# Cross attention: the high and low parts of queries and keys made on 128 partitions and folded into the stacks by DMA, with two residual tiles

## The chip, the cores and the metric

The kernel runs on one core of a Trainium2 chip. TensorE (PE) multiplies matrices into PSUM, VectorE (DVE), ScalarE (ACT) and GpSimd (POOL) work element by element, and SyncE (SP) issues all the DMAs spoken of here. The metric is the time of one execution on the device in microseconds (us); the median of three runs stands for a kernel.

## The reference, cut to what matters

Three residual layers follow each other: self attention, cross attention, feed forward. The change touches the second alone.

```
x1 = x  + self_attention(layernorm(x))
x2 = x1 + cross_attention(layernorm(x1), ctx, mask)      # x: [8, 512, 512], ctx: [8, 512, 512]
out = x2 + feed_forward(layernorm(x2))

# cross_attention(q, k = v = ctx): 16 heads of 32
qh, kh, vh = heads(q @ Wq + bq), heads(k @ Wk + bk), heads(v @ Wv + bv)
scores = einsum('bhqd,bhkd->bhqk', qh, kh) / sqrt(32)
scores = where(mask == 0, -1e9, scores)
return merge(softmax(scores) @ vh) @ Wo + bo
```

## The kernel before, in words

Cross attention takes the 8 batch elements one after the other: the first and the last are written out, elements 1 to 6 are one hardware loop. An element has four groups g = 0 to 3 of four heads each; the 128 rows of a group are 4 heads of 32. Float32 accuracy comes from splitting every operand into a high part and the small rest, the low part. A stack `qs` or `ks` holds for each head the blocks (high, low, high) or (high, high, low) on 3 x 32 partitions, then a row for the mask's bias and a row for the maxima, so that one matmul over 97 or 98 rows makes the whole product.

In group g TensorE interleaves, in a written order: the turn of the row maxima (`turn_max`, L1467, a group's first matmul; its start is called T below), the 12 matmuls of the K projection of the next group (L1401 to L1403), the 16 key scores of this group (`k_steps`, L1448) with their exponentials on ScalarE (`exps`, L1647), the values and sums (L1479 and L1485), the 16 query scores of the next group (L1462) with their row maxima on VectorE (L1802), the Q projection of the group after the next, and the "pieces" (V projections, output projections). In g=2 the next element's x and ctx are turned as well. The projections share the two PSUM banks of `p_work`; a table `USE` gives the order in which they are taken, and a bank is free when its reader has counted up `work_read`.

At a group's start VectorE runs, in program order: `low_q` (L1784, four subtractions on 32 partitions, for the next group's Q, made out of a copy `q_all`), in g=3 the four instructions of `mask_rows` for the next element (L1751 to L1758), `divide` of the previous group (`RECIPROCAL` L1810 and the product L1812), and `low_k` (L1794, four instructions on 32 partitions, which read the K projection in PSUM). The values of the new group may not overwrite `p_out` before `divide` has read it: L1479 waits for `y_made`. ScalarE runs `keep_max` (L1655), `high_k` of heads 0 and 1 (L1633), the exponentials 0 and 1, `high_k` of heads 2 and 3, then the exponentials 2 to 7. SyncE copies the finished high block to its second place, one DMA for Q (`repeat_q`) and one for K (`repeat_k`), both L1266, writes the maxima's row (L1277) and the bias row (L1260), and moves the residual `res`, four tiles that are loaded together (L1282) and stored one by one (L1286). GpSimd adds biases: `keep_v` (L1348) and `res_bias` (L1353).

## Time and profile before

| quantity | value |
|---|---|
| runs | 2919.45, 2919.59, 2926.48 us, median 2919.59 |
| profiled execution | 2916.41 us, its span 2914.7 us |
| granted TensorE clock, mean | 0.969 |
| busy share of the span | PE 90%, VectorE 64%, PE weight loads 60%, ScalarE 43%, GpSimd 10% |
| TensorE lines with the most idle time in the span | L1448, 51.4 us, and L1462, 29.2 us |

Cross attention lies between 1183 and 2321 us of the span, about 133.5 us an element; self attention lies ahead of it, feed forward behind. The shares are means over the three layers; a line's idle time is that of the engine just ahead of its instructions.

### The profile page before, as it was taken

To read this page: it belongs to the slowest core of one execution; us is meant where nothing else is said; L and a number is where in the kernel's file an instruction comes from. 1 tells how busy PE (TensorE), PEld (TensorE's weight loads), DVE (VectorE), ACT (ScalarE), POOL (GpSimd) and SP (SyncE) were. 2 spreads that over 40 slices of the span, in tenths; PEclk is the share of its full clock that TensorE was granted. 3 is DMA by queue.
4 is the path that set the end of the run, shared out by engine and by line. 5 is a ranking of instruction groups with operands and counts; after the bars stand their busy time and mean duration, and the time that the engine had idled before them with its cause. 6 is when DMAs were issued, how large, how long until landed. Compare 5 with 4: busy or idle time off the path is not lost. (4 is left out here: it accounts for less than half of the span.)

```text
span 2914.7 us, 43042 instructions
## 1 busy us (share of the span) xinstructions
PE 2637.0 (90%) x15344; PEld 1747.3 (60%) x15344; DVE 1856.9 (64%) x2680; ACT 1241.3 (43%) x2216; POOL 305.1 (10%) x465
## 2 busy tenths in 40 slices
PE   7989999999999997688989989898989689999999
PEld 5666666666666664444545545454555278888887
DVE  5776667676666764566877787877777363333332
ACT  4454444444444533245555455555555232222221
POOL 1111212121111111101010000001010000000000
PEclk8999999999999998799999999999999899999999
DMA  3111111111111111311111111111111230010000
GB/s 120 30 52 41 48 45 45 44 45 44 45 45 45 45 30 37 123 44 34 55 55 62 44 51 44 51 44 47 47 47 27 78 117 29 29 33 29 32 33 19
DMA packets 62726, 140.93 MB, mean 48 GB/s; under 512 B 9352, under 2 KB 10376, under 8 KB 57480
## 3 DMA queue, kind: packets, MB, share of 16 engines
q1 hardware_dynamic: 62592, 138.97, 16.1%
q8 instruction: 105, 1.72, 0.2%
q14 instruction: 29, 0.24, 0.0%
HBM read 71.05 MB, written 25.17 MB: 33 GB/s over the span
## 5 line engine op out<-in xcount | busy, mean ns | idle before, releaser
L1802 DVE TENSOR_REDUCE xa_negmax<-xa_p_query 128x1 f32<-128x512 f32 x512 | 343.1, 687 | 177.0 <-PE xa_p_query L1462 171.3
L1647 ACT ACTIVATE xa_prob<-xa_p_key,xa_m_scale 128x512 f32<-128x512 f32 x512 | 335.6, 686 | 186.4 <-PE xa_p_key L1448 180.8
L904 DVE TENSOR_REDUCE sa_negmax<-sa_p_query 128x1 f32<-128x384 f32 (+3 forms) x384 | 226.7, 599 | 219.0 <-PE sa_p_query L487 218.0
L1448 PE MATMUL xa_p_key<-xa_qs,xa_ks 98*128 98x512 f32 x512 | 208.3, 438 | 51.4 <-ACT xa_prob L1647 48.5
L1462 PE MATMUL xa_p_query<-xa_ks,xa_qs 97*128 97x512 f32 x512 | 227.4, 449 | 29.2 <-DVE xa_negmax L1802 26.3
L1462 PEld LDWEIGHTS xa_p_query<-xa_ks,xa_qs 97*128 97x128 f32 x512 | 97.2, 191 | 188.0 <-DVE xa_negmax L1802 146.1
L2232 DVE SCALAR_TENSOR_TENSOR ff_h<-ff_pu,ff_silu 128x512 f32<-128x512 f32 x96 | 66.4, 691 | 210.0 <-ACT ff_silu L2154 209.7
L1448 PEld LDWEIGHTS xa_p_key<-xa_qs,xa_ks 98*128 98x128 f32 x512 | 96.1, 194 | 152.7 <-ACT xa_prob L1647 126.2
L2154 ACT ACTIVATE ff_silu<-ff_pg 128x512 f32<-128x512 f32 x96 | 57.3, 597 | 293.5 <-PE ff_pu L2104 293.5
L479 PE MATMUL sa_p_query<-sa_ks,sa_qs 96*128 96x256 f32 (+2 forms) x512 | 167.7, 371 | 5.9 <-issue 2.2
L461 PE MATMUL sa_p_key<-sa_qs,sa_ks 97*128 97x256 f32 (+2 forms) x512 | 139.0, 363 | 18.2 <-ACT sa_prob_even L759 11.3
L2117 PE MATMUL ff_pd<-ff_wd,ff_hh 128*128 128x512 f32 x384 | 154.4, 402 | 0.0
L2104 PE MATMUL ff_pu<-ff_xh,ff_wu 128*128 128x512 f32 x384 | 152.5, 397 | 0.0
L2104 PE MATMUL ff_pg<-ff_xh,ff_wg 128*128 128x512 f32 x384 | 152.5, 397 | 0.0
L1479 PE MATMUL xa_p_out<-xa_prob,xa_v 128*32 128x512 f32 x1024 | 141.4, 624 | 11.9 <-DVE xa_y L1812 4.1
L2104 PE MATMUL ff_pg<-ff_xl,ff_wg 128*128 128x512 f32 x384 | 152.1, 396 | 0.0
L2104 PE MATMUL ff_pu<-ff_xl,ff_wu 128*128 128x512 f32 x384 | 152.0, 396 | 0.0
L2117 PE MATMUL ff_pd<-ff_wd,ff_hl 128*128 128x512 f32 x384 | 151.4, 394 | 0.0
L1485 PE MATMUL xa_p_sum<-xa_prob,xa_ones 128*32 128x512 f32 x1024 | 146.6, 647 | 0.0
L461 PEld LDWEIGHTS sa_p_key<-sa_qs,sa_ks 97*128 97x128 f32 x512 | 80.3, 191 | 94.8 <-issue 55.0
L766 ACT ACTIVATE sa_zh<-sa_y 128x512 fp32r<-128x512 f32 x32 | 20.2, 632 | 269.8 <-DVE sa_y L936 269.8
L421 PE MATMUL sa_p_work<-sa_xh,sa_w_k_hi 128*128 128x512 f32 x256 | 106.8, 417 | 18.8 <-ACT sa_ka L717 18.2
(225 smaller groups left out, 5800.9 us busy)
## 6 DMA issues: line engine op xcount, KB each, us to landing
sa_rows<-in_x SPq DMA_DIRECT2D x8, 1024.0 KB, 6.7
sa_qs<-sa_qs SPq DMA_DIRECT2D x32, 256.0 KB, 2.9
sa_ks<-sa_ks SPq DMA_DIRECT2D x32, 256.0 KB, 2.9
sa_res<-in_x SPq DMA_DIRECT2D x8, 1024.0 KB, 5.4
x<-sa_res SPq DMA_DIRECT2D x32, 256.0 KB, 3.3
xa_rows<-x SPq DMA_DIRECT2D x8, 1024.0 KB, 5.6
xa_v_next<-in_ctx SPq DMA_DIRECT2D x8, 1024.0 KB, 5.4
xa_qs<-xa_qs SPq DMA_DIRECT2D x32, 256.0 KB, 2.9
```

The costliest lines, as they stand in the source:

```text
L421: pe.matmul(out, lhs_hi(k), rhs_hi(k), start=(k == 0), stop=False)
L461: mm = pe.matmul(p_key[:, n % 2, i * WIDE:i * WIDE + SEQ - start], ks[0:ROWS, slot, h, kt * P:(kt + 1) * P], qs[0:ROWS, slot, h, start:SEQ ...
L479: pe.matmul(out, qs[0:MAX_ROW, slot, h, qt * P:(qt + 1) * P], ks[0:MAX_ROW, slot, h, 0:stop], start=(i == 0), stop=False, skip_group_check ...
L904: dve.tensor_reduce(dst, src, AX_X, ALU.max, negate=True).then_inc(s["max_made"], 1)
L1448: pe.matmul(p_key[:, n % 2, :], ks[0:ROWS, slot, h, kt * P:(kt + 1) * P], qs[0:ROWS, slot, h, :], start=True, stop=True).then_inc(s["key_s ...
L1462: pe.matmul(p_query[:, n % 2, :], qs[0:MAX_ROW, slot, h, qt * P:(qt + 1) * P], ks[0:MAX_ROW, slot, h, :], start=True, stop=True).then_inc( ...
L1479: pe.matmul(p_out[h * HEAD:(h + 1) * HEAD, :], v[:, kt, g * P + h * HEAD:g * P + (h + 1) * HEAD], prob[:, (GROUP * kt + h) % P_RING, :], s ...
L1485: mm = pe.matmul(p_sum[h * HEAD:(h + 1) * HEAD, :], ones[:, :], prob[:, (GROUP * kt + h) % P_RING, :], start=(kt == 0), stop=(kt == TT - 1))
L1647: act.activation(prob[:, n % P_RING, :], p_key[:, n % 2, :], ACT.Exp, scale=m_scale[:, 0:1]).then_inc(s["exp_made"], 1)
L1802: dve.tensor_reduce(negmax[:, h, qt:qt + 1], p_query[:, n % 2, :], AX_X, ALU.max, negate=True)\
L2104: mm = pe.matmul(bank[:, m % 2, :], w[:, k, m * P:(m + 1) * P], part[:, k, :], start=(k == 0 and part is xh), stop=(k == KT - 1 and part i ...
L2117: mm = pe.matmul(pd[:, t % 2, :], part[:, m, t * P:(t + 1) * P], wd[:, m, :], start=(m == 0 and part is hh), stop=(m == HT - 1 and part is ...
```

## The change

1. High and low parts are made on all 128 partitions of a group at once: `high_q` and `high_k` are one ScalarE instruction each from PSUM into `qk_hi`, `low_q` and `low_k` one VectorE instruction each from PSUM into `qk_lo`. `keep_q` and `q_all` are gone, and the bank of Q is freed by `low_q`.
2. Three DMAs (`place_q`, `place_k`) fold each 128 x 512 tile into the 32 partitions x 4 heads of a stack block: the high part into two blocks, the low part into one. The columns of Wq and Wk are permuted accordingly when they are split at the start (`high_w`, `low_w`, the latter 16 instructions of 128 columns for each), and each bias column comes in four DMAs.
3. On VectorE `low_k` stands first in a group, then `mask_rows` (g=3) and `divide`; `low_q` stands behind the twelfth row maximum of the group before. On ScalarE all of `high_k` stands ahead of the exponentials.
4. `res` has two tiles instead of four, loaded, biased and stored one by one.
5. The bias row is placed once an element for each slot, and the mask is worked on in place; the weights are staged in other tiles.

```diff
-        res = a.sb("res", [P, TT, DIM])
+        res = a.sb("res", [P, RES_RING, DIM])
...
-        q_all = a.sb("q_all", [P, SEQ])
+        qk_hi = a.sb("qk_hi", [P, 2, SEQ], F32R)
+        qk_lo = a.sb("qk_lo", [P, 2, SEQ], F32R)
...
-        staged = [v[:, :, :], res[:, :, :], prob[:, 0:GROUP, :], prob[:, GROUP:P_RING, :]]
+        staged = [v[:, :, :], prob[:, 0:GROUP, :], prob[:, GROUP:P_RING, :], v[:, :, :]]
...
-                def twice(raw, block, b, c, made, done):
-                    slot = c % SLOTS
-                    sp.wait_ge(s[made], GROUP * (GROUPS * b + c + 1))
-                    sp.dma_start(raw[block * HEAD:(block + 1) * HEAD, slot, :, :], raw[0:HEAD, slot, :, :]).then_inc(done[slot], DMA)
...
+                def place_q(b, c):
+                    t, slot = GROUPS * b + c, c % SLOTS
+                    sp.wait_ge(s["q_hi"], t + 1)
+                    for block in (0, 2):
+                        sp.dma_start(qs_raw[block * HEAD:(block + 1) * HEAD, slot, :, :], qk_hi[:, 0, :].bitcast(F32)).then_inc(q_placed[slot], DMA)
+                    taken(sp, use_group(b, c, "q"))
+                    sp.dma_start(qs_raw[HEAD:2 * HEAD, slot, :, :], qk_lo[:, 0, :].bitcast(F32)).then_inc(q_placed[slot], DMA)
+                def place_k(b, c):
+                    t, slot = GROUPS * b + c, c % SLOTS
+                    sp.wait_ge(s["k_hi"], t + 1)
+                    for block in (0, 1):
+                        sp.dma_start(ks_raw[block * HEAD:(block + 1) * HEAD, slot, :, :], qk_hi[:, 1, :].bitcast(F32)).then_inc(k_placed[slot], DMA)
+                    taken(sp, use_group(b, c, "k"))
+                    sp.dma_start(ks_raw[2 * HEAD:3 * HEAD, slot, :, :], qk_lo[:, 1, :].bitcast(F32)).then_inc(k_placed[slot], DMA)
...
-                def load_res(b):
-                    at_least(sp, s["res_stored"], DMA * TT * b)
-                    sp.dma_start(res[:, :, :], element(x1_v, b)).then_inc(s["res_loaded"], DMA)
+                def load_res(b, t):
+                    at_least(sp, res_stored[t % RES_RING], DMA * res_fills(b, t))
+                    sp.dma_start(res[:, t % RES_RING, :], token_tile(x1_v, b, t)).then_inc(res_loaded[t % RES_RING], DMA)
                 def store(b, t):
                     taken(sp, use_out(b, t))
-                    sp.dma_start(token_tile(x2_v, b, t), res[:, t, :]).then_inc(s["res_stored"], DMA)
+                    sp.dma_start(token_tile(x2_v, b, t), res[:, t % RES_RING, :]).then_inc(res_stored[t % RES_RING], DMA)
...
                         if not last or g < GROUPS - 1:
-                            repeat_k(*later(b, g + 1))
-                            place_bias(*later(b, g + 1))
+                            place_k(*later(b, g + 1))
+                        if g == GROUPS - 1 and not last:
+                            place_bias(b + 1, 0)
+                        if g == 0 and not first:
+                            place_bias(b, 1)
...
+                        if g == 1 and not first:
+                            store(b - 1, 0)
+                            load_res(b - 1, 2)
+                            store(b - 1, 1)
+                            load_res(b - 1, 3)
                         if g == 2:
                             if not first:
-                                for t in range(TT):
-                                    store(b - 1, t)
-                            load_res(b)
+                                store(b - 1, 2)
+                                store(b - 1, 3)
+                            load_res(b, 0)
+                            load_res(b, 1)
...
-                def res_bias(b):
-                    pool.wait_ge(s["res_loaded"], DMA * (b + 1))
-                    for t in range(TT):
-                        pool.tensor_tensor(res[:, t, :], res[:, t, :], bo_b[:, :], ALU.add).then_inc(s["res_ready"], 1)
+                def res_bias(b, t):
+                    pool.wait_ge(res_loaded[t % RES_RING], DMA * (res_fills(b, t) + 1))
+                    pool.tensor_tensor(res[:, t % RES_RING, :], res[:, t % RES_RING, :], bo_b[:, :], ALU.add).then_inc(s["res_ready"], 1)
...
+                    if not first:
+                        res_bias(b - 1, 2)
+                        res_bias(b - 1, 3)
+                    res_bias(b, 0)
+                    res_bias(b, 1)
...
-                        pe.wait_ge(s["q_lo"], t + 1)
-                        taken(pe, use_group(b, c, "k"))
-                        pe.wait_ge(q_twice[slot], DMA * stack_fills(b, c))
-                        pe.wait_ge(k_twice[slot], DMA * stack_fills(b, c))
-                        pe.wait_ge(bias_placed[slot], DMA * stack_fills(b, c))
+                        pe.wait_ge(q_placed[slot], PLACES * DMA * stack_fills(b, c))
+                        pe.wait_ge(k_placed[slot], PLACES * DMA * stack_fills(b, c))
+                        pe.wait_ge(bias_placed[slot], DMA * (b + 1))
                         at_least(pe, s["max_kept"], t)
...
-                def keep_q(b, c):
-                    place = use_group(b, c, "q")
-                    filled(act, place)
-                    at_least(act, s["q_lo"], GROUPS * b + c)
-                    act.activation(q_all[:, :], p_work[:, place[0], :], ACT.Identity, bias=bq_c[:, c:c + 1]).then_inc(work_read[place[0]], 1)
                 def high_q(b, c):
-                    t, slot = GROUPS * b + c, c % SLOTS
-                    taken(act, use_group(b, c, "q"))
-                    at_least(act, s["key_scores"], STEPS * (t - 1))
-                    for h in range(GROUP):
-                        act.activation(qs[0:HEAD, slot, h, :], q_all[h * HEAD:(h + 1) * HEAD, :], ACT.Copy).then_inc(s["q_hi"], 1)
-                def high_k(b, c, *heads):
-                    t, slot, place = GROUPS * b + c, c % SLOTS, use_group(b, c, "k")
+                    t, place = GROUPS * b + c, use_group(b, c, "q")
                     filled(act, place)
                     at_least(act, s["key_scores"], STEPS * (t - 1))
-                    for h in heads:
-                        rows_h = slice(h * HEAD, (h + 1) * HEAD)
-                        act.activation(ks[0:HEAD, slot, h, :], p_work[rows_h, place[0], :], ACT.Identity, bias=bk_c[rows_h, c:c + 1])\
-                            .then_inc(s["k_hi"], 1)
+                    if c or not first_of(b):
+                        prev = before(b, c)
+                        act.wait_ge(q_placed[prev[1] % SLOTS], PLACES * DMA * stack_fills(*prev))
+                    act.activation(qk_hi[:, 0, :], p_work[:, place[0], :], ACT.Identity, bias=bq_c[:, c:c + 1]).then_inc(s["q_hi"], 1)
+                def high_k(b, c):
+                    t, place = GROUPS * b + c, use_group(b, c, "k")
+                    filled(act, place)
+                    at_least(act, s["key_scores"], STEPS * (t - 1))
+                    if c or not first_of(b):
+                        prev = before(b, c)
+                        act.wait_ge(k_placed[prev[1] % SLOTS], PLACES * DMA * stack_fills(*prev))
+                    act.activation(qk_hi[:, 1, :], p_work[:, place[0], :], ACT.Identity, bias=bk_c[:, c:c + 1]).then_inc(s["k_hi"], 1)
...
-                            high_k(*next_, 0, 1)
+                            high_k(*next_)
                         exps(0, 1)
-                        if after:
-                            high_k(*next_, 2, 3)
                         exps(2, 3)
...
-                            keep_q(*later(b, g + 2))
+                            high_q(*later(b, g + 2))
                         high_next(7)
-                        if not last or g < GROUPS - 2:
-                            high_q(*later(b, g + 2))
...
+                def low_part(which, b, c, name, made_hi, bias):
+                    place = use_group(b, c, name)
+                    dve.wait_ge(s[made_hi], GROUPS * b + c + 1)
+                    dve.scalar_tensor_tensor(out=qk_lo[:, which, :], in0=p_work[:, place[0], :], scalar=bias[:, c:c + 1],
+                                             in1=qk_hi[:, which, :].bitcast(F32), op0=ALU.add, op1=ALU.subtract)\
+                        .then_inc(work_read[place[0]], 1)
                 def low_q(b, c):
-                    t, slot = GROUPS * b + c, c % SLOTS
-                    for h in range(GROUP):
-                        dve.wait_ge(s["q_hi"], GROUP * t + h + 1)
-                        low = dve.tensor_tensor(qs[HEAD:2 * HEAD, slot, h, :], q_all[h * HEAD:(h + 1) * HEAD, :],
-                                                qs[0:HEAD, slot, h, :].bitcast(F32), ALU.subtract)
-                    low.then_inc(s["q_lo"], 1)
+                    low_part(0, b, c, "q", "q_hi", bq_c)
                 def low_k(b, c):
-                    t, slot, place = GROUPS * b + c, c % SLOTS, use_group(b, c, "k")
-                    for h in range(GROUP):
-                        rows_h = slice(h * HEAD, (h + 1) * HEAD)
-                        dve.wait_ge(s["k_hi"], GROUP * t + h + 1)
-                        low = dve.scalar_tensor_tensor(out=ks[2 * HEAD:3 * HEAD, slot, h, :], in0=p_work[rows_h, place[0], :],
-                                                       scalar=bk_c[rows_h, c:c + 1], in1=ks[0:HEAD, slot, h, :].bitcast(F32),
-                                                       op0=ALU.add, op1=ALU.subtract)
-                    low.then_inc(work_read[place[0]], 1)
+                    low_part(1, b, c, "k", "k_hi", bk_c)
...
-                    dve.tensor_tensor(wl[n][:, :, :], staged[i], wh[n][:, :, :].bitcast(F32), ALU.subtract).then_inc(s["w_lo"], 1)
+                    if n in ("wq", "wk"):
+                        lo, hi = (w[:, :, :].rearrange("p k (g d h) -> p (k g) d h", g=GROUPS, h=GROUP) for w in (wl[n], wh[n]))
+                        for n in range(KT * GROUPS):
+                            done = dve.tensor_tensor(lo[:, n], by_dim(staged[i])[:, n], hi[:, n].bitcast(F32), ALU.subtract)
+                        done.then_inc(s["w_lo"], 1)
+                    else:
+                        dve.tensor_tensor(wl[n][:, :, :], staged[i], wh[n][:, :, :].bitcast(F32), ALU.subtract).then_inc(s["w_lo"], 1)
...
+                low_q(0, 0)
                 mask_rows(0)
                 low_c(0, 2)
                 low_c(0, 3)
                 low_w(2)
-                low_q(0, 0)
                 low_k(0, 0)
                 low_w(3)
                 keep_values(0, 0)
+                low_q(0, 1)
                 for n in range(STEPS):
                     row_max(0, 0, n)
...
-                        if not last or g < GROUPS - 1:
-                            low_q(*next_)
+                        if after:
+                            low_k(*next_)
                         if g == GROUPS - 1 and not last:
                             mask_rows(b + 1)
                         if some:
                             divide(*prev)
-                        if after:
-                            low_k(*next_)
...
-                        maxima(12, 13, 14)
+                        maxima(12)
+                        if not last or g < GROUPS - 2:
+                            low_q(*later(b, g + 2))
+                        maxima(13, 14)
```

The order of the instructions shows the move on VectorE and on SyncE (the first element's code is shown for VectorE, where the loop's reads alike; 32x512 are one head's rows). VectorE before, from the row maxima at the end of g=2 into g=3:

```order
L1802 TENSOR_REDUCE xa_negmax<-xa_p_query 128x1 x4
L1784 TENSOR_TENSOR xa_qs<-xa_q_all,xa_qs 32x512 x4
L1751 TENSOR_SCALAR xa_m<-xa_m_int 128x512
L1753 TENSOR_REDUCE xa_m_any<-xa_m 128x1
L1755 TENSOR_SCALAR xa_m_big<-xa_m_any 128x1
L1758 TENSOR_SCALAR xa_m_int<-xa_m,xa_m_big 1x512
L1810 RECIPROCAL xa_y<-xa_p_sum 128x512
L1812 TENSOR_TENSOR xa_y<-xa_p_out,xa_y 128x512
L1794 SCALAR_TENSOR_TENSOR xa_ks<-xa_p_work,xa_bk_c,xa_ks 32x512 x4
```

VectorE now, at the same place of the program (`bk_c` marks the low part of K, `bq_c` that of Q):

```order
L1813 SCALAR_TENSOR_TENSOR xa_qk_lo<-xa_p_work,xa_bq_c,xa_qk_hi 128x512
L1826 TENSOR_REDUCE xa_negmax<-xa_p_query 128x1 x3
L1813 SCALAR_TENSOR_TENSOR xa_qk_lo<-xa_p_work,xa_bk_c,xa_qk_hi 128x512
L1781 TENSOR_SCALAR xa_m_int<-xa_m_int 128x512
L1783 TENSOR_REDUCE xa_m_any<-xa_m_int 128x1
L1785 TENSOR_SCALAR xa_m_big<-xa_m_any 128x1
L1788 TENSOR_SCALAR xa_m_int<-xa_m_int,xa_m_big 1x512
L1834 RECIPROCAL xa_y<-xa_p_sum 128x512
L1836 TENSOR_TENSOR xa_y<-xa_p_out,xa_y 128x512
```

The low part of K has moved from behind the divide to the front of the group, ahead of the mask and the divide, and the low part of Q from the front of the group to a place between the row maxima of the group before.

SyncE now, inside the loop, from the end of g=0 through g=1 (`ISA` and `REGISTER_ALU` rows belong to its waits):

```order
L1281 DMA xa_qs<-xa_qk_lo 32x4x512
L1295 DMA xa_qs<-xa_negmax_t 1x16x128
L1288 DMA xa_ks<-xa_qk_hi 32x4x512 x2
L1218 REGISTER_ALU
L1290 DMA xa_ks<-xa_qk_lo 32x4x512
L1305 ISA
L1305 DMA x<-xa_res 128x512
L1210 ISA
L1301 ISA
L1301 DMA xa_res<-x 128x512
```

Three placements of K stand where one copy stood, and the residual's stores and loads alternate behind them.

## Rows read from the trace of the kernel before

**Rows 1.** Windows: stretch, length, busy PE, PEld, DVE, ACT, POOL (instructions), granted clock, DMA.

```profile
1648.83:1681.89 33.06, 30.66 (x146) 16.21 (x144) 24.36 (x32) 17.17 (x27) 3.06 (x2) 0.95 0.26 80
1783.71:1815.25 31.54, 29.22 (x147) 15.91 (x146) 24.27 (x32) 17.16 (x27) 3.06 (x2) 1.00 0.27 84
1790.00:1920.00 130.00, 118.42 (x598) 64.54 (x598) 99.54 (x140) 69.08 (x112) 12.51 (x9) 0.99 0.17 51
```

**Rows 2.** Waits from 1250 to 2300: engine, line, releaser; total us, times, longest us.

```profile
PE xa_p_key L1448 <- ACT xa_prob L1647: 48.5, 56, 1.7
...
PE xa_p_query L1462 <- DVE xa_negmax L1802: 23.8, 18, 1.9
```

**Rows 3.** Timelines, start of a g=2 group: start us, length us, instruction, [idle before, releaser].

```profile
1712.83 0.28 PE L1467 MATMUL xa_p_query<-xa_ident,xa_negmax 128*16 128x128 f32 x1
1720.76 0.49 PE L1448 MATMUL xa_p_key<-xa_qs,xa_ks 98*128 98x512 f32 x1 [1.20 <-ACT xa_prob L1647]
1721.33 1.06 PE L1479 MATMUL xa_p_out<-xa_prob,xa_v 128*32 128x512 f32 x8
1724.68 0.48 PE L1462 MATMUL xa_p_query<-xa_ks,xa_qs 97*128 97x512 f32 x1
...
1712.66 2.77 DVE L1784 TENSOR_TENSOR xa_qs<-xa_q_all,xa_qs 32x512 fp32r<-32x512 f32 x4
1715.46 3.36 DVE L1810 RECIPROCAL xa_y<-xa_p_sum 128x512 f32<-128x512 f32 x1
1718.85 0.69 DVE L1812 TENSOR_TENSOR xa_y<-xa_p_out,xa_y 128x512 f32<-128x512 f32 x1
1719.58 3.04 DVE L1794 SCALAR_TENSOR_TENSOR xa_ks<-xa_p_work,xa_bk_c,xa_ks 32x512 fp32r<-32x512 f32 x4
...
1715.90 1.39 ACT L1633 ACTIVATE xa_ks<-xa_p_work,xa_bk_c 32x512 fp32r<-32x512 f32 x2 [2.49 <-PE xa_p_work L1403]
```

**Rows 4.** Timelines, start of the g=3 group that follows, with the mask.

```profile
1749.21 0.38 PE L1467 MATMUL xa_p_query<-xa_ident,xa_negmax 128*16 128x128 f32 x1
1758.41 1.07 PE L1479 MATMUL xa_p_out<-xa_prob,xa_v 128*32 128x512 f32 x8
...
1750.98 0.43 DVE L1751 TENSOR_SCALAR xa_m<-xa_m_int 128x512 f32<-128x512 int32 x1
1752.87 3.36 DVE L1810 RECIPROCAL xa_y<-xa_p_sum 128x512 f32<-128x512 f32 x1
...
1752.97 1.39 ACT L1633 ACTIVATE xa_ks<-xa_p_work,xa_bk_c 32x512 fp32r<-32x512 f32 x2 [2.99 <-PE xa_p_work L1403]
```

**Rows 5.** Timelines, start of the g=0 group that follows.

```profile
1783.71 0.27 PE L1467 MATMUL xa_p_query<-xa_ident,xa_negmax 128*16 128x128 f32 x1
1792.73 1.07 PE L1479 MATMUL xa_p_out<-xa_prob,xa_v 128*32 128x512 f32 x8 [0.52 <-DVE xa_y L1812]
...
1791.89 0.69 DVE L1812 TENSOR_TENSOR xa_y<-xa_p_out,xa_y 128x512 f32<-128x512 f32 x1
...
1786.86 1.38 ACT L1633 ACTIVATE xa_ks<-xa_p_work,xa_bk_c 32x512 fp32r<-32x512 f32 x2 [2.50 <-PE xa_p_work L1403]
```

**Rows 6.** Timelines of GpSimd and VectorE, in g=2 and in the next g=3.

```profile
1731.49 5.89 POOL L1353 TENSOR_TENSOR xa_res<-xa_res,xa_bo_b 128x512 f32<-128x512 f32 x4 [28.27 <-DMA xa_res<-x]
...
1732.45 2.58 DVE L1816 TENSOR_TENSOR xa_yl<-xa_y,xa_yh 128x512 fp32r<-128x512 f32 x2
1767.77 0.68 DVE L1816 TENSOR_TENSOR xa_yl<-xa_y,xa_yh 128x512 fp32r<-128x512 f32 x1
```

**Rows 7.** VectorE's groups by form: busy us, mean ns of one, idle before.

```profile
L1832 DVE TENSOR_TENSOR xa_wq_lo<-xa_v,xa_wq_hi 128x2048 fp32r<-128x2048 f32 x1 | 2.3, 2279 | 0.0
```

**Rows 8.** Timeline of VectorE, end of cross attention: first and last of four residual additions.

```profile
2310.31 0.69 DVE L1827 TENSOR_TENSOR xa_res<-xa_p_work,xa_res 128x512 f32<-128x512 f32 x1 [5.65 <-PE xa_p_work L1403]
...
2318.71 0.69 DVE L1827 TENSOR_TENSOR xa_res<-xa_p_work,xa_res 128x512 f32<-128x512 f32 x1 [2.03 <-PE xa_p_work L1403]
```

**Rows 9.** DMA issues: out<-in, queue, KB each, median us from issue to landing.

```profile
xa_qs<-xa_qs SPq DMA_DIRECT2D x32, 256.0 KB, 2.9
```

More of the change, by code:

```diff
@@ L1073, in cross_attention @@
         P_RING = 2 * GROUP
+        RES_RING = 2
+        PLACES = 3
         w_names = ("wq", "wk", "wv", "wo")
@@ L1290, in _ @@
                     with nc.allow_non_contiguous_dma(reason="a bias column"):
-                        sp.dma_start(col[:, :], src.rearrange("(g p) -> p g", p=P)).then_inc(s["b_loaded"], DMA)
+                        for g in range(GROUPS):
+                            sp.dma_start(col[:, g:g + 1], src[g * P:(g + 1) * P].rearrange("(h d) -> d h", h=GROUP)).then_inc(s["b_loaded"], DMA)
                 for b_b, src in ((bv_b, bv), (bo_b, bo)):
@@ L1327, in _ @@
                     store(BATCH - 1, t)
-                sp.wait_ge(s["res_stored"], DMA * TT * BATCH)
+                    if t < TT - RES_RING:
+                        load_res(BATCH - 1, t + RES_RING)
+                for i in range(RES_RING):
+                    sp.wait_ge(res_stored[i], DMA * TT // RES_RING * BATCH)
             @block.gpsimd
@@ L1361, in _ @@
                 pool.wait_ge(s["stacks_set"], 2)
-                pool.wait_ge(s["b_loaded"], 4 * DMA)
+                pool.wait_ge(s["b_loaded"], (2 * GROUPS + 2) * DMA)
                 def batch(b, first, last):
@@ L1663, in _ @@
                 high_w(2)
-                act.wait_ge(s["b_loaded"], 4 * DMA)
-                keep_q(0, 0)
+                act.wait_ge(s["b_loaded"], (2 * GROUPS + 2) * DMA)
+                high_q(0, 0)
                 high_c(0, 2)
                 high_c(0, 3)
-                high_q(0, 0)
-                high_k(0, 0, 0, 1, 2, 3)
+                high_k(0, 0)
                 high_w(3)
-                keep_q(0, 1)
                 high_q(0, 1)
```

52 lines of the change are left out of this document (30 added, 22 removed).

## The prediction

> **What bounds the kernel now.** I read the windows first. In a stretch of one element TensorE is busy 118.4 of 130 us, VectorE 99.5, ScalarE 69.1 [rows 1]: cross attention is bound by TensorE, and a change off it pays only where it ends one of TensorE's waits. Next the list of waits, which names the two that matter: the key scores wait 48.5 us for ScalarE's exponentials, in 56 places, and the query scores 23.8 us for row maxima [rows 2]. Then the timeline of a group's start, with T for the start of the maxima's turn, shows the first of them. In g=2 (T = 1712.83) the K projection is done at T+3.07, where ScalarE begins `high_k`; the second pair of its instructions stands ahead of the exponentials 2 and 3, so the fifth key score starts only at T+7.93, after a stall of 1.20, and the first value matmul follows at T+8.50 [rows 3]. g=1 looks the same. What else the value matmul needs is the end of `divide` of the group before: started at T+2.63, done at T+6.71 (3.36 and 0.69 us), so it has 1.8 us to spare [rows 3]. In g=0 it has none: the value matmul starts at T+9.02, having waited 0.52 for `xa_y`, which ended 0.15 before [rows 5]. Behind the value matmul TensorE runs its written order with no slack that could take a shift back, so I count a shift there as a shift of the group's end.
>
> **The splits on 128 partitions.** The four instructions of `low_q` take 2.77 us and those of `low_k` 3.04, 0.69 and 0.76 each; two of `high_k` take 1.39, 0.69 each [rows 3]. The product of `divide`, on 128 partitions, also takes 0.69 for 512 columns [rows 3], so I price an instruction of 128 rows like one of 32: VectorE loses 5.81 - 1.52 = 4.3 us a group, and ScalarE 4 us. By itself this ends the stall of the fifth key score in part: without the second pair the exponential 2 waits only for its key score, and the group's first value matmul could start 0.69 earlier, at T+7.81. That would be 31 groups x 0.69 = 21 us.
>
> **Divide behind low_k.** It doesn't come, because of the order on VectorE: `low_k` now stands ahead of `divide`, and it needs `high_k`, which needs the end of the K projection. From the start of `high_k`, H, the chain is 0.69 (high) + 0.03 + 0.76 (low) + 0.03 + 3.36 + 0.03 + 0.69 + 0.15 = 5.74 until the value matmul (the gaps of 0.03 and the 0.15 as between neighbours in rows 3 and 5). What VectorE used to do while it waits for H, `low_q`, is gone from there, so it idles some 3 us.
> - g=1 and g=2: H = T+3.07, value matmul at T+8.81 instead of T+8.50: +0.3 in each of 16 groups, +4.9.
> - g=0: H = T+3.15 [rows 5], T+8.89 instead of T+9.02: -0.13 in 7 groups, -0.9. The first element's g=0 has nothing to divide and keeps the 0.69. Together -1.6.
> - g=3, elements 0 to 6: `mask_rows` stands between and takes 1752.87 - 1750.98 = 1.89 us [rows 4]. H = 1752.97 - 1749.21 = T+3.76, so T+3.76 + 5.74 + 1.89 = T+11.39 instead of T+9.20 [rows 4]: +2.19, 7 times, +15.3. TensorE then idles about 3 us in one piece.
>
> **Low part of Q between the maxima.** One instruction of 0.76 us delays the maxima 13 to 15, and it frees the bank. In g=0 and g=3 VectorE has idle time there. In g=1 I take 0.2 and in g=2 0.1 for each of seven groups, +2; the bounds are 0 and 0.76 for these 14, +0 to +11. I stay near the lower end, since maxima of 0.69 alternate with waits for scores.
>
> **Residual by tiles.** In g=2 four `res_bias` of GpSimd run 5.89 us from 1731.49, and the two low parts of y on VectorE, inside that time, take 2.58 together; one alone takes 0.68 [rows 6]. With two tiles at a time, loaded earlier, I expect `res_bias` to end ahead of these two, so 2.58 - 1.36 = 1.22 us come back, and the stall of a query score behind them with it; six elements, -7.3. The bounds are -7.3 and 0 (if GpSimd runs at the same time still); I take the first, since the tiles can now be biased before the group's middle. At the end of the layer the loads of tiles 2 and 3 wait for a store: store, load and bias are 2.9 + 2.9 + 1.47 = 7.3 us (a 256 KB copy lands in 2.9 [rows 9], a bias takes 5.89 / 4 [rows 6]), while the additions lie 2.8 apart, 2318.71 - 2310.31 over three [rows 8], two of them 5.6. So +1.7; bounds 0 and 4.5, if a store takes another 2.8.
>
> **The start of the layer.** `low_w` of Wq is one instruction of 2.28 us for 2048 columns, 1.11 ns each [rows 7]; a 512-column one of 0.69 [rows 3] has then a fixed part of 0.12. Sixteen of 128 columns are 16 x (0.14 + 0.12) = 4.2 us, +1.9, and the first x turn waits for it. The strided read may make it more: up to twice, +6. The order of the low parts moves the K projection by about +1. I take +3, bounds +1 to +7. The eight bias columns and the second bias row lie beside the weights' loads: nothing, or some us if ScalarE's first `high_q` must wait for them, inside that bound.
>
> **Sum.** 4.9 - 1.6 + 15.3 + 2 - 7.3 + 1.7 + 3 = +18.0. The profiled execution took 2916.41, of which 2914.7 is the span: 2934.4 for such an execution. The median of the runs shown is 3.2 above it: 2937.6, say 2937.
>
> **DMAs, costed at nothing.** There are six copies of 256 KB a group instead of two. The first query score is at T+11.85 (1724.68) [rows 3], and needs all of K. The high copies go at T+3.8, the low one at T+4.6. If they run side by side, the last lands near T+4.6 + 0.5 + 2.9 = T+8; the cover is then 4 us. DMA engines are used for a quarter of the time now [rows 1].
>
> **Rivals.**
> 1. *Copies one after the other.* Each waits for the one before: 3.8 + 3 x 2.9 = T+12.5, against a first query score at T+12.15 in g=1 and g=2 (with the +0.3) and T+11.7 in g=0: 0.35 to 0.8 us in 23 groups, +8 to +18, 2945 to 2955. In g=3 the delay of the divide hides it. It decides when the low copy lands after T+12. For it speaks that all go through one queue; against it the low DMA share. By the Trainium skill, "DMA: Bandwidth & Descriptors", section "Anatomy of one DMA — SWDGE (gpsimd) path", whose figures are for DMAs issued by GpSimd, a copy has a fixed 2.0 us and moves 436 KB a us: an estimate of 2.6 us for one and 3.8 for three at once, with no wait. The 2.9 of rows 9 is near the first, and no row shows three.
> 2. *The clock falls in each g=3.* A g=0 group with granted clock 0.95 took 33.06 us, one with 1.00 31.54 [rows 1]: 1.5 us. With 3 us of idle in one piece each of the seven may get one: +10.6, 2948. It may as well only move a fall that an element has now, since its mean of 0.99 [rows 1] leaves some. The Trainium skill, "TensorE: Matmul & The Clock Gate", section "Part 1: The HAM clock gate", has it that the throttled state is the default and that activity releases it; by this a long idle piece speaks for the fall, and the 0.95 of rows 1 shows that falls happen here.
> 3. *VectorE's relief goes further.* If the 4.3 us a group end all waits of query scores for maxima, 23.8 us [rows 2], of which 7.3 are in the sum, the other 16.5 make it 2921: no change. Against it: VectorE is idle ahead of the first maxima, (`low_k` ends at 1722.62, the first query score starts at 1724.68 [rows 3]), so it can't run ahead of the scores.
> 4. *Faster.* The gain of the fifth key score is kept where no mask stands between, and the mask is no later: this needs `divide` to start by T+3.6. Then -21 - 7.3 + 2 + 4.7 = -21, 2898. The K projection's end at T+3.07 plus 0.72 + 0.79 puts it at T+4.6; a split of half the price would be needed, and in g=3 even that isn't enough.
>
> **Chances.** The sum as it stands 0.50, with its own range 2929 to 2944; rival 1 0.13; rival 2 0.15; rival 3 0.14; rival 4 0.08. The range 2914 to 2955 leaves out rival 4 and the edges of 1 and 3. A measurement tells 0.3% from no change, 8.8 us: faster 0.09, same 0.19 (rival 3 and the low end of the sum), slower 0.72.
>
> **What would show it.** In the changed kernel the first value matmul must wait for `xa_y` in every group, at about T+8.8, and at T+11.4 with some 3 us idle in g=3, while the key scores' 48.5 us for exponentials shrink little or turn into that wait; VectorE idles ahead of `low_k`. The two low parts of y should take 0.68 each. Wrong would be: value matmuls at T+7.8 (rival 4), first query scores that wait for a DMA (rival 1), a clock below 0.95 in g=3 windows (rival 2), or groups with no wait for maxima (rival 3).

## The result and the profile after

The changed kernel takes 2948.41 us (median of 4 runs, 2945.61 to 2954.11), the kernel before, run beside it, 2920.24: a ratio of 1.0094, interval 1.0072 to 1.0116, 28 us slower. Forecast were 2937 us, 2914 to 2955. The profiled execution took 2950.93 us, 34.5 more than the profiled one of before, so the two profiles lie 6.3 us further apart than the medians. One kernel's executions differ: 25 of the kernel before, run beside e1 to e4, lie between 2911.0 and 2929.6 us, the longer ones mostly at the lower mean clock, and a profile shows one of them. Where the 34.5 us lie, between the first matmul of each group (T) and the ends of the layer, against the terms of the prediction:

| stretch | predicted | measured |
|---|---|---|
| start of the layer to the first T | +3 | 73.25 - 62.35 = +10.9 |
| eight g=0 groups | -1.6 | -0.8 |
| eight g=1 groups | +2.4 + 1.4 | +0.9 |
| eight g=2 groups | +2.4 + 0.7 - 7.3 | -6.9 |
| seven g=3 groups | +15.3 | +26.5 |
| last g=3 and the end of the layer | +1.7 | +2.1 |
| the layers ahead and behind | 0 | +1.8 |

The list of waits of the changed kernel, 1250 to 2300 us (engine, line, releaser; total us, times, longest), to be held against [rows 2]:

```profile
PE xa_p_out L1516 <- DVE xa_y L1836: 31.7, 30, 2.8
PE xa_p_key L1487 <- ACT xa_prob L1683: 19.8, 40, 0.9
PE xa_p_query L1499 <- DVE xa_negmax L1826: 16.3, 11, 1.9
PE xa_p_key L1487 <- DMA xa_qs<-xa_negmax_t: 8.3, 17, 2.1
...
PE xa_p_query L1499 <- DMA xa_ks<-xa_m_int: 1.2, 4, 0.3
```

The key scores' wait for exponentials fell from 48.5 to 19.8 us. In its place the value matmul waits for the divide in 30 groups (in 9 before, 4.1 us). The query scores' waits for row maxima fell from 23.8 to 16.3 us, by about the 7.3 that the sum held for them, so rival 3 did not come. A wait that stood nowhere in the forecast has grown: the first key score waits for the row of the maxima, a DMA, in 17 groups instead of 2. The last row is the sign of rival 1, small as it is.

The timelines of TensorE, VectorE and SyncE at the start of the g=2 group that answers to [rows 3] (T = 1732.64):

```profile
1732.64 0.28 PE L1504 MATMUL xa_p_query<-xa_ident,xa_negmax 128*16 128x128 f32 x1
1736.06 0.72 PE L1487 MATMUL xa_p_key<-xa_qs,xa_ks 98*128 98x512 f32 x2 [0.38 <-DMA xa_qs<-xa_negmax_t]
1740.53 0.50 PE L1487 MATMUL xa_p_key<-xa_qs,xa_ks 98*128 98x512 f32 x1 [0.54 <-ACT xa_prob L1683]
1741.32 1.07 PE L1516 MATMUL xa_p_out<-xa_prob,xa_v 128*32 128x512 f32 x8 [0.29 <-DVE xa_y L1836]
1744.68 0.48 PE L1499 MATMUL xa_p_query<-xa_ks,xa_qs 97*128 97x512 f32 x1
...
1736.44 0.75 DVE L1813 SCALAR_TENSOR_TENSOR xa_qk_lo<-xa_p_work,xa_bk_c,xa_qk_hi 128x512 fp32r<-128x512 f32 x1 [3.99 <-ACT xa_qk_hi L1670]
1737.11 3.35 DVE L1834 RECIPROCAL xa_y<-xa_p_sum 128x512 f32<-128x512 f32 x1
...
1733.25 0.58 SPq L1295 DMA_DIRECT2D xa_qs<-xa_negmax_t  x1
1737.74 0.55 SPq L1290 DMA_DIRECT2D xa_ks<-xa_qk_lo  x1
```

VectorE idles 3.99 us ahead of `low_k`, the divide starts at T+4.47, and the value matmul at T+8.68 (before T+8.50). The fifth key score starts at T+7.89, against T+7.93 before: its own stall is shorter, but the first key score starts at T+3.42, where it was at T+2.87 before. The maxima's row that it waits for is issued at T+0.61 and lands at T+3.29, behind the three copies of Q of the group before, the last of which lands at T+3.12.

The g=3 group that answers to [rows 4] (T = 1767.91), and its window and the one of the g=0 before it (columns as in [rows 1]):

```profile
1767.91 0.38 PE L1504 MATMUL xa_p_query<-xa_ident,xa_negmax 128*16 128x128 f32 x1
1779.30 1.36 PE L1516 MATMUL xa_p_out<-xa_prob,xa_v 128*32 128x512 f32 x8 [2.79 <-DVE xa_y L1836]
1781.33 1.94 PE L1522 MATMUL xa_p_sum<-xa_prob,xa_ones 128*32 128x512 f32 x8
```

```profile
1668.54:1701.53 32.99, 30.69 (x147) 16.04 (x146) 18.71 (x25) 12.51 (x20) 2.56 (x2) 0.95 0.50 106
1767.91:1806.10 38.19, 34.31 (x162) 18.99 (x159) 19.75 (x27) 12.52 (x20) 2.57 (x2) 0.93 0.33 45
```

The value matmul is at T+11.39, to the hundredth where the sum had it, after 2.79 us of idle. Behind it TensorE works at the lower of its two levels (granted clock 0.5): eight matmuls of the sums take 1.94 us, while the same eight take 1.07 elsewhere. To put a number on the falls of the clock I take for each of the 31 groups its length times (1 - granted clock), from one windows row each like these, and add them up: before 27.3 us, 3.1 of them in g=3; changed 42.3, and 19.8 in g=3. In the seven g=3 groups the value matmul came 14.8 us later in all. The other 11.7 of the 26.5 lie behind it, where a group takes 25.3 us at full clock: they are the falls. (The sum of losses grew by 16.7 there: it also counts low clock in which TensorE idles, so it overstates.)

The start of the layer, on TensorE, ScalarE and VectorE, and the landing of the copies (issue to landing, median), which was 2.9 us in [rows 9]:

```profile
1207.23 1.97 PE L1424 MATMUL xa_p_work<-xa_ident,xa_rows 128*128 128x128 f32 x8 [3.07 <-DVE xa_xl L1800]
1221.60 1.11 PE L1424 MATMUL xa_p_work<-xa_ident,xa_v_next 128*128 128x128 f32 x4 [3.73 <-DVE xa_qk_lo L1813]
1240.52 1.09 PE L1499 MATMUL xa_p_query<-xa_ks,xa_qs 97*128 97x512 f32 x2 [4.69 <-issue]
...
1212.32 3.87 ACT L1637 ACTIVATE xa_wk_hi<-xa_prob 128x2048 fp32r<-128x2048 f32 x1
1230.22 0.69 ACT L1670 ACTIVATE xa_qk_hi<-xa_p_work,xa_bk_c 128x512 fp32r<-128x512 f32 x1 [6.87 <-PE xa_p_work L1442]
...
1201.99 4.58 DVE L1859 TENSOR_TENSOR xa_wq_lo<-xa_v,xa_wq_hi 128x128 fp32r<-128x128 f32 x16
```

```profile
xa_ks<-xa_qk_hi SPq DMA_DIRECT2D x64, 256.0 KB, 5.6
xa_ks<-xa_qk_lo SPq DMA_DIRECT2D x32, 256.0 KB, 6.7
xa_qs<-xa_negmax_t SPq DMA_DIRECT2D x32, 8.0 KB, 2.6
```

The low part of Wq takes 4.58 us instead of 2.28, the strided high part of Wk 3.87 instead of 1.90, and the second turn of ctx waits 3.73 us behind them for the low part of Q (before, 0.30 us for `q_all`). Then the first query score comes 10.3 us after K's high part instead of 6.7: that is the three copies, which run beside those of Q here; Q's last lands at 1234.47, K's at 1240.43. The 5.6 is a median of two kinds: in a g=1 group of the loop the first high copy lands 4.2 us after its issue, the second 5.6 and the low one 6.7.

### The profile page after: what moved, and what is told of

The parts are those of the page before. It is cut to its first block and busy times, and to the rows that moved or that the text cites. A ratio compares the mean times of both kernels' runs of the same rounds, so it can differ in the third digit from the quotient of the medians.

```text
span 2949.2 us, 42756 instructions
## 1 busy us (share of the span) xinstructions
PE 2661.5 (90%) x15344; PEld 1748.9 (59%) x15344; DVE 1702.9 (58%) x2518; ACT 1099.9 (37%) x1992; POOL 298.0 (10%) x465
```

## The experiments

Each is the changed kernel with one edit unless it says otherwise. In the table T to T is from the first to the last group's T, and the loss at the clock is the sum described above. Both come from one profiled execution each, which lies up to 7 us from its kernel's median (e6: 2935.38).

| kernel | median us | ratio to before, interval | T to T | loss at the clock (g=3) |
|---|---|---|---|---|
| before | 2920.24 | | 1031.9 | 27.3 (3.1) |
| changed | 2948.41 | 1.0094, 1.0072 to 1.0116 | 1051.6 | 42.3 (19.8) |
| e1 divide first | 2920.45 | 1.0010, 0.9996 to 1.0024 | 1018.8 | 25.5 (0.0) |
| e2 mask first | 2924.09 | 1.0023, 1.0010 to 1.0036 | 1024.6 | 25.4 (2.1) |
| e3 one copy | 2967.28 | 1.0169, 1.0141 to 1.0196 | 1067.9 | 65.1 (24.4) |
| e4 ring alone, on before | 2919.18 | 0.9999, 0.9981 to 1.0016 | 1032.3 | 39.1 (7.2) |
| e6 start | 2942.42 | 1.0081, 1.0050 to 1.0112 | 1045.0 | 35.7 (13.8) |
| e7 best | 2912.74 | 0.9977, 0.9958 to 0.9996 | 1014.2 | 20.5 (0.3) |
| e8 divide first, one copy | 2888.92 | 0.9898, 0.9867 to 0.9928 | 985.0 | 10.5 (1.0) |
| e9 second queue | 2912.34 | 0.9986, 0.9968 to 1.0004 | 1017.6 | 23.9 (0.0) |

**e1, the divide first.**

```diff
+                        if some:
+                            divide(*prev)
                         if after:
                             low_k(*next_)
                         if g == GROUPS - 1 and not last:
                             mask_rows(b + 1)
-                        if some:
-                            divide(*prev)
```

> The changed kernel (2948.4 us) with one edit on VectorE: at a group's start divide stands first, then low_k, then mask_rows. Theory (divide behind low_k and the mask costs the gain of the fifth key score and 2 us in each g=3, and the idle there brings the falls of the clock): the value matmul starts at about T+7.8 in all groups instead of T+8.7, T+8.8 and T+10.6 to T+11.4; 23 x 0.9 + 7 x (3.1 + 1.7) = 54 us less, about 2894. Rival 1 (copies): low_k now ends near T+4.9, the copy of the low part lands 6.7 us later at T+11.6 or after, and the first query score, due at T+11, waits 0.6 to 1 us in 23 groups: 14 to 23 us come back, 2908 to 2917. Rival 2 (the falls of the clock have another cause): 12 us less gain, about 2906.

2920.45 us: the loss of the change is gone, but not more. (T to T is 13.1 us shorter than before; the start and the end of the layer take it back.) TensorE at a g=1 group's start (T = 1818.19), and two rows of the waits, 1250 to 2300:

```profile
1821.59 0.73 PE L1487 MATMUL xa_p_key<-xa_qs,xa_ks 98*128 98x512 f32 x2 [0.37 <-DMA xa_qs<-xa_negmax_t]
1826.68 1.07 PE L1516 MATMUL xa_p_out<-xa_prob,xa_v 128*32 128x512 f32 x8
1830.07 0.47 PE L1499 MATMUL xa_p_query<-xa_ks,xa_qs 97*128 97x512 f32 x1 [0.23 <-issue]
```

```profile
PE xa_p_query L1499 <- DMA xa_ks<-xa_m_int: 13.2, 11, 1.3
PE xa_p_key L1487 <- DMA xa_qs<-xa_negmax_t: 11.8, 17, 2.2
```

The value matmul no longer waits for the divide, and in g=3 there is neither the idle ahead of it nor a fall. From element 1 on it is at T+7.9 in g=0, and at T+7.8 to T+7.9 in the last four g=3 groups. But in g=1 and g=2 it is at T+8.5, since the key scores start half a microsecond late behind the maxima's row, and the first query score stays at T+11.9 or later. The eleven waits in the first row lie in g=0 and g=3, 1.0 to 1.3 us each, where the bias row is queued behind K's copies; the profile names it as the last to come. e8 will show that it doesn't hold the query score where the copies are gone. So the theory holds for the falls, and for the value matmul in g=0 and most of g=3, where rival 1 then takes most of the gain; in g=1 and g=2 it is the late maxima's row, which neither had.

**e2, the mask first.**

```diff
+                        if g == GROUPS - 1 and not last:
+                            mask_rows(b + 1)
                         if after:
                             low_k(*next_)
-                        if g == GROUPS - 1 and not last:
-                            mask_rows(b + 1)
```

> The changed kernel with one edit on VectorE: in g=3 mask_rows stands ahead of low_k, in the time in which VectorE waits for high_k, then low_k and divide as they are. Theory (delay by the mask plus falls of the clock that follow from TensorE's idle): the value matmul of g=3 starts at T+8.7 instead of T+10.6 to T+11.4, 2.1 us less in 7 groups, and the falls in g=3, 1.7 us each, are gone: 27 us less, about 2922. Rival (falls independent of the idle): 15 us less, about 2933, with the half-speed matmuls still in g=3. The other groups don't change by either.

2924.09, 24 us less. In the g=3 group at T = 1886.59 the value matmul is at T+8.70 (T+8.7 to T+8.8 in four of the seven, T+9.2 to T+9.5 in the others, whose K projection ends later), and the window shows full clock:

```profile
1895.29 1.06 PE L1516 MATMUL xa_p_out<-xa_prob,xa_v 128*32 128x512 f32 x8
```

```profile
1886.59:1920.59 34.00, 32.38 (x162) 18.09 (x159) 19.46 (x27) 12.63 (x20) 2.56 (x2) 1.00 0.39 53
```

The seven g=3 groups are 26.4 us shorter: 13.5 ahead of the value matmul and 12.9 behind it, where none of the seven has a fall any more. Four instructions moved into a time in which their engine is idle are worth almost the whole loss, and without the idle the falls of g=3 are gone (the 2.1 left lie ahead of the value matmul). That each such idle brings a fall doesn't follow: e6 has the idle in all seven and a fall in four.

**e3, one copy for each stack.**

```diff
-                    for block in (0, 1):
+                    fill = first_of(b) and c < SLOTS
+                    for block in (0, 1) if fill else (0,):
...
-                    taken(sp, use_group(b, c, "k"))
-                    sp.dma_start(ks_raw[2 * HEAD:3 * HEAD, slot, :, :], qk_lo[:, 1, :].bitcast(F32)).then_inc(k_placed[slot], DMA)
+                    if fill:
+                        taken(sp, use_group(b, c, "k"))
+                        sp.dma_start(ks_raw[2 * HEAD:3 * HEAD, slot, :, :], qk_lo[:, 1, :].bitcast(F32)).then_inc(k_placed[slot], DMA)
```

The same stands in `place_q`, and the counts that TensorE and ScalarE wait for follow.

> The changed kernel with one of the three copies per stack: after the first fill of each slot, only the first high block is copied; the second high block and the low block of the stacks keep what the first fill put there, so the scores leave out their correction terms. Theory (copies are covered in the middle groups, though they take 5.6 to 6.7 us each): 0 to 4 us less, 2944 to 2948; the start of the layer keeps its three copies and its length of 73 us. Rival (copies cost time in each group): 8 to 18 us less, 2930 to 2940. For the copies themselves: if they share the engines, one alone lands near 2.9 us after its issue; if the folded form with its shorter pieces is slow, one alone still takes about 5.

2967.28: 19 us slower with less to copy, which neither theory had. The landing of one copy, and the value matmul of a g=1 group (T = 1846.74):

```profile
xa_ks<-xa_qk_hi SPq DMA_DIRECT2D x34, 256.0 KB, 3.9
```

```profile
1855.43 1.06 PE L1520 MATMUL xa_p_out<-xa_prob,xa_v 128*32 128x512 f32 x8 [0.93 <-DVE xa_y L1840]
```

The first key score no longer waits for the maxima's row, and the same time now lies ahead of the value matmul: 0.93 us in one piece, where the changed kernel has 0.38 and 0.29. The chain through the divide sets the end as before. What is longer is the loss at the clock: by 22.8 us, while T to T grew by 16.3; 18.2 of the 22.8 lie in g=1 and g=2. That the longer pieces bring these falls fits, but was not shown by itself: in g=0 the piece is 1.06 us in both kernels and the loss 6.8 in both. For the copies: 3.9 us alone in the folded form against 2.9 in [rows 9], so part is the form; 4.2, 5.6 and 6.7 for the three, so part is sharing.

**e4, the two residual tiles alone, on the kernel before.** The diff is that of `load_res`, `store`, `res_bias` and `staged` in the change.

> The kernel before (2920.2 us) with the two residual tiles alone (and the weights staged in the other tiles, which they need). Theory: the low parts of y in g=2 no longer run beside GpSimd, 1.2 us less in six elements, and the end of the layer is 2 us longer: 5 us less, about 2915. Rival: GpSimd only meets another instruction of VectorE, and nothing is gained: 2920 to 2923.

2919.18, no difference. In every element the two low parts of y now take 1.28 us together, as this row of VectorE shows for the one that answers to [rows 6], where it was 2.58:

```profile
1735.63 1.28 DVE L1839 TENSOR_TENSOR xa_yl<-xa_y,xa_yh 128x512 fp32r<-128x512 f32 x2
```

So the mechanism is there, and with 1.3 us in six elements of the expected size. The group shortens too where the clock is full: the g=2 group of element 6 takes 34.24 us (row as in [rows 1]), that of element 1 34.23, where the kernel before has 35.33 and 35.53 in its two at full clock.

```profile
2117.43:2151.67 34.24, 30.03 (x169) 16.95 (x165) 27.02 (x38) 21.17 (x36) 2.57 (x2) 1.00 0.18 50
```

The whole time didn't follow: T to T is 0.4 longer, with 11.8 more lost at the clock, 4.9 of it in g=2. In this profile the falls hide the gain; what brought them is open.

**e6, the start of the layer.**

```diff
-                        for n in range(KT * GROUPS):
-                            done = dve.tensor_tensor(lo[:, n], by_dim(staged[i])[:, n], hi[:, n].bitcast(F32), ALU.subtract)
-                        done.then_inc(s["w_lo"], 1)
+                        dve.tensor_tensor(lo, by_dim(staged[i]), hi.bitcast(F32), ALU.subtract).then_inc(s["w_lo"], 1)
...
+                mask_rows(0)
                 low_w(1)
                 low_q(0, 0)
-                mask_rows(0)
```

> The changed kernel with two edits at the start of the layer alone: the low parts of Wq and Wk are one instruction of VectorE each instead of sixteen, and the first mask_rows stands ahead of the low part of Wk, where VectorE waits. Theory (the start grew by 10.9 us: 2.3 by the low part of Wq, 3.8 by Wk's split and the turns that wait behind it, the rest by the folding copies of K, 9.3 us from the high part to the first query score): a single instruction of 2048 permuted columns takes 2.3 to 3 us, so 1.6 to 2.3 us come back at Wq and 2 to 4 at Wk; the first group starts 4 to 6 us earlier, 2943 us. Rival (the permuted order itself is slow, not the number of instructions): each takes 4 us or more, and 0 to 2 us come back.

2942.42, and the first T is 4.6 us earlier after the layer's start (68.7 instead of 73.25), as expected. But the single instruction is not as fast as thought, VectorE's group by form:

```profile
L1858 DVE TENSOR_TENSOR xa_wq_lo<-xa_v,xa_wq_hi 128x2048 fp32r<-128x2048 f32 x1 | 3.7, 3743 | 0.0
```

3.74 against 4.58 in sixteen pieces and 2.28 in the plain order [rows 7]: 1.5 us are the permuted read, 0.8 the number of instructions. The rival has the larger part of the slowness; the 0.8 is what comes back at Wq. Of the other 3.8 us 1.3 lie ahead of the K projection, behind Wk's low part, 1.1 in the K projection itself, and 1.2 in the copies: with the mask made earlier SyncE issues the bias row 9 us and Q's copies behind it 7 us earlier, so that Q's have landed before K's go (K's last lands 7.1 us after its issue instead of 8.3).

This profile holds more. Its g=3 groups wait for the divide as those of the changed kernel do, but in three of the seven the clock stays at its full level. One at T = 1624.77:

```profile
1635.34 1.06 PE L1516 MATMUL xa_p_out<-xa_prob,xa_v 128*32 128x512 f32 x8 [2.01 <-DVE xa_y L1836]
```

```profile
1624.77:1660.65 35.88, 32.23 (x161) 18.09 (x158) 19.75 (x27) 12.63 (x20) 2.56 (x2) 1.00 0.37 50
```

The same idle of 2.0 us with a fall makes a group of 38.2 us. Of the 6.6 us by which T to T is shorter than in the changed kernel 6.0 lie in g=3, and this execution lies 7 us below the median of its kernel. So the idle of g=3 can bring a fall, and need not.

**e8, the divide first and one copy.** The diffs of e1 and e3 together.

> Divide first, as in e1_divide_first, and only the first high block copied after the first fills, as in e3_one_copy (the scores leave out their correction terms). Theory (with the copies away, the maxima's row lands 0.8 us earlier and the key scores start on time, so the gain of the fifth key score that the prediction worked out is there): value matmul at T+7.8 in g=1 and g=2 instead of T+8.5, first query score near T+11.1 instead of T+11.9, 0.7 us in 23 groups: 16 us under e1_divide_first, about 2904, plus or minus the falls of the clock, which may come at other places. Rival (something else than the copies holds the start at T+8.5): value matmul at T+8.5 still, and no gain.

2888.92, 32 us under e1 and twice what was expected. It is no kernel to keep, since its scores lack the correction terms. TensorE at a g=1 group's start (T = 1796.64):

```profile
1799.52 0.63 PE L1491 MATMUL xa_p_key<-xa_qs,xa_ks 98*128 98x512 f32 x2
1804.50 1.06 PE L1520 MATMUL xa_p_out<-xa_prob,xa_v 128*32 128x512 f32 x8
1807.49 0.40 PE L1503 MATMUL xa_p_query<-xa_ks,xa_qs 97*128 97x512 f32 x1
```

The value matmul is at T+7.86, the first query score at T+10.85, with the bias row placed as in e1. From element 1 on the value matmul is there in all groups but two of g=3 (0.4 us later), and the first query score too, but for 0.4 us more in these two and in g=2, where it stands behind a turn. This is, with 0.65 us, the gain that the prediction worked out for the fifth key score: two things cover it, the divide (e1 against the changed kernel) and the copies (e8 against e1), and either one is enough to hide the other, as e3 showed. Of the 33.8 us by which T to T is shorter than in e1 some 15 are in the loss at the clock (25.5 to 10.5), the rest is near the 16 expected.

Which copies do it differs by group; this is read from the timelines, as Q's and K's copies were not taken away apart. In g=1 the time from the value matmul to the next T is 22.4 us in the kernel before, the changed one, e1 and e8 alike (at full clock), although the first query score comes 3.0, 3.2, 3.4 and 3.0 us behind the value matmul: K's copies make it wait there, and it costs nothing. What costs in g=1 and g=2 is the maxima's row, late behind Q's copies. In g=0 the first query score of e1 is 4.5 us behind the value matmul, and the rest takes 23.3 us instead of 22.6: there K's copies, with the bias row behind them, cost 0.8.

**e7, the best that came of it.** The edit of e6, and the divide taken apart:

```diff
+                        if some:
+                            invert(*prev)
                         if after:
                             low_k(*next_)
+                        if some:
+                            divide(*prev)
                         if g == GROUPS - 1 and not last:
                             mask_rows(b + 1)
-                        if some:
-                            divide(*prev)
```

`invert` is the reciprocal alone, and `divide` the product alone.

> The edits of the start as in e6, and VectorE in the order reciprocal, low_k, product of the divide, mask_rows at each group's start: low_k is as early as in the changed kernel and the divide's end no later than T+5.4. Theory (copies and the maxima's row hold the group's start): value matmul at T+8.5, first query score at T+11.9 as with divide first, which the landing of K's three copies sets; so about the time of e1_divide_first less the 4 to 6 us of the start: 2915, within 0.3% of the kernel before or a little under it. Rival (the low part of K half a microsecond earlier also lets the first query score start earlier): 0.4 us in 23 groups more, 2905.

2912.74, 0.9977 of the kernel before (0.9958 to 0.9996): faster than both, by little. TensorE at a g=1 group's start (T = 1805.76):

```profile
1814.21 1.06 PE L1516 MATMUL xa_p_out<-xa_prob,xa_v 128*32 128x512 f32 x8
...
1817.66 0.47 PE L1499 MATMUL xa_p_query<-xa_ks,xa_qs 97*128 97x512 f32 x1 [0.29 <-issue]
```

The value matmul is at T+8.4 and the first query score at T+11.9 in g=1 and g=2, so `low_k` half a microsecond earlier bought nothing there.

**e9, a second queue.**

```diff
-                    for block in (0, 1):
-                        sp.dma_start(ks_raw[block * HEAD:(block + 1) * HEAD, slot, :, :], qk_hi[:, 1, :].bitcast(F32)).then_inc(k_placed[slot], DMA)
+                    sp.dma_start(ks_raw[0:HEAD, slot, :, :], qk_hi[:, 1, :].bitcast(F32)).then_inc(k_placed[slot], DMA)
...
                     act.activation(qk_hi[:, 1, :], p_work[:, place[0], :], ACT.Identity, bias=bk_c[:, c:c + 1]).then_inc(s["k_hi"], 1)
+                    act.wait_ge(s["k_hi"], t + 1)
+                    act.dma_start(ks_raw[HEAD:2 * HEAD, c % SLOTS, :, :], qk_hi[:, 1, :].bitcast(F32)).then_inc(k_placed[c % SLOTS], DMA)
```

> e7_best, with the second high copy of K issued by ScalarE right behind its high_k instead of by SyncE, so that the low copy is issued 0.6 us earlier and two queues hold the three copies. Theory (the three copies share the engines, so the landing is set by their bytes): the first query score moves from T+11.9 by the earlier issue alone, to T+11.3 at best, 0.6 us in 23 groups less, 2899 to 2913; ScalarE's issue of 0.5 us ahead of the first exponentials is hidden, since the third key score comes at T+6.7. Rival (issue order doesn't matter, the bytes do): first query score at T+11.9 still, 2913. Other rival (one queue works its copies off one after the other, two don't): first query score at T+10.9, as with one copy, 2890.

2912.34 against 2912.74: nothing. The landings, by issuing queue:

```profile
xa_ks<-xa_qk_hi SPq DMA_DIRECT2D x32, 256.0 KB, 4.2
xa_ks<-xa_qk_hi ACTq DMA_DIRECT2D x32, 256.0 KB, 6.2
xa_ks<-xa_qk_lo SPq DMA_DIRECT2D x32, 256.0 KB, 7.2
```

The low copy is issued at T+4.6 instead of T+5.1, and lands as much later after its issue. The first query score stays at T+11.9: 768 KB from T+3.8 to T+11.8, whichever queue issues them.

## Why the prediction was right, and where it was not

The direction and its main cause held; the sum did not, and the wide range did. The sum's own range, 2929 to 2944 with half of the chances, leaves out 2948.41. The divide behind `low_k` makes the value matmul wait in every group: T+8.68 in g=1 and g=2 (worked out T+8.81), T+8.84 in g=0 (T+8.89), T+10.6 to T+11.4 in g=3 (T+11.39). That one of these met the sum to the hundredth is luck: there `high_k` starts at T+3.90, 0.14 later than assumed, and the chain behind it is 0.13 shorter. Four of the seven are at T+10.6, as the sum took one g=3 group for all; since the same groups were earlier before, too, the 14.8 us still came near the 15.3. The two low parts of y went from 2.58 to 1.28 us, and g=2 lost 6.9 us in all. The end of the layer grew by 2.1 for 1.7. The low part of Q between the maxima cost nothing to be seen: g=1 is 0.2 us longer at full clock, about what its value matmul is late (0.17), so the +2 was too much.

Four things were off:
- *The clock.* It was rival 2 with 0.15, worth 10.6 us, and it came: 11.7 us in g=3, with windows of 0.91 to 0.95. e2 takes the idle away and the falls go with it, so a term for it belonged into the sum; not seven falls for certain, as e6 has four in seven. By the Trainium skill, "TensorE: Matmul & The Clock Gate", section "Part 1: The HAM clock gate", activity releases the throttle. The traces agree in direction: behind the value matmul of g=3 they have seven falls and four with the idle, and none without it.
- *The start of the layer*, +3 within bounds of 1 to 7, was 10.9. The price of an instruction on permuted columns was taken from plain rows, the high parts were not priced at all (3.87 for 1.90 us), and the order of the low parts, taken as +1, makes a turn of ctx wait 3.73 us instead of 0.30. The three copies of K were costed at nothing: from K's high part to the first query score it is 10.3 us instead of 6.7, 3.6 of the 10.9.
- *The DMAs costed at nothing.* K's copies land near T+8.0, T+10.0 and T+11.8 in g=1, not all by T+8: one behind the other, as rival 1 has it, but some 2 us apart and not 2.9. Its sign, a first query score that waits for a DMA, is there, with 0.3 us in g=0 and less than 0.1 in g=1, and costs nothing: "no slack" behind the value matmul is not true of the first query score, which may come some 0.5 us later without a longer group (e8). (The T+11.85 that the prediction has for g=1 and g=2 is that of g=2; in g=1 it was T+11.49.) The estimate from the Trainium skill, "DMA: Bandwidth & Descriptors", section "Anatomy of one DMA — SWDGE (gpsimd) path", 2.6 us for one copy and 3.8 for three, does not fit these DMAs: 3.9 alone, and 4.2, 5.6 and 6.7 for the three were measured, and the measurement decides.
- *What takes the fifth key score's gain.* The prediction named the divide alone. e1 shows that without it the copies take the same gain: those of Q delay the maxima's row by 0.8 us (2.6 instead of 1.8), those of K hold the first query score of g=0 and g=3. e8 without both has it.

The forecast came out 11 us low because the first two errors point the same way; the clock's 11.7 and the start's 7.9 together are more than the gap, and the other stretches (g=1 and g=2 came out 5.6 below their terms) and the distance of the profiles from the medians take part of it back. So it is luck, too, that the 2948 of rival 2 is met to the us: it has the falls, but not the start.

## What to carry to other kernels

When a split is moved from many small instructions to a few wide ones, look at what the freed engine does next in its written order: here an instruction that must wait 4 us was put ahead of one that could have run, and four instructions that fit into that wait were put behind it. Price the copies that fold a wide tile back by their bytes together, not by the landing of one, and include the small DMAs that are queued behind them. And where two causes hold the same instruction, taking either away can show little or nothing, as e1 (0.2 us) and e3 (none) did for the value matmul of g=1; take away both, as e8 did (0.8), before one is ruled out.

## What was not expected of the hardware

- Three folded copies of 256 KB (128 x 512 into 32 x 4 x 512) take 8 us from the first issue to the last landing and land some 2 us apart, from one queue or from two (e9); one alone lands in 3.9, against 2.9 for 32 rows onto 32 rows.
- ScalarE needs 3.75 and 3.87 us for 128 x 2048 elements read with a stride of 32 elements, where the plain order took 1.91 and 1.90; VectorE 3.74 instead of 2.28.
- Less DMA work made the kernel 19 us slower (e3), with 22.8 us more lost at the granted clock. Idle pieces of TensorE of 2.0 to 2.8 us once a group were followed by a fall in seven of seven groups in one execution (changed kernel) and in four of seven in another (e6), and what decides between them is open.
